# GpSimd takes every third low part of the last tile's K0 rows, and the early-row sums of the last three halves

## The edit

Of the last tile's 22 units every third (`SPLIT` + 2, + 5, ... + 20, seven in all) has its low part made by GpSimd, with a semaphore of its own (`s_kp`); VectorE makes the other fifteen. The mixes of halves 5, 6 and 7 go from VectorE to GpSimd as a plain addition: ScalarE now scales both early rows ahead of it. GpSimd's ten operations have a fixed order: mix 5, two low parts, mix 6, three low parts, mix 7, two low parts. Whoever waited for the number of low parts now waits for both semaphores (`splits_done`), or for the one that belongs to the unit (`lo_done`). The diff:

```diff
--- before.py
+++ after.py
@@ -306,6 +306,26 @@
         def k_lo(u):
 
             return k_split[(u - SPLIT) % PAIRS * 2 + 1]
+
+        def by_pool(u):
+
+            return (u - SPLIT) % PAIRS == PAIRS - 1
+
+        def splits_done(eng, n):
+
+
+            eng.wait_ge(s_kl, n - n // PAIRS)
+            if n >= PAIRS:
+                eng.wait_ge(s_kp, n // PAIRS)
+
+        def lo_done(eng, u):
+
+
+            n = u - SPLIT + 1
+            if by_pool(u):
+                eng.wait_ge(s_kp, n // PAIRS)
+            else:
+                eng.wait_ge(s_kl, n - n // PAIRS)
 
         def raw_of(n):
 
@@ -413,6 +433,8 @@
         s_xsl = sem("x0_lo_ready")
         s_kh = sem("k_hi_ready")
         s_kl = sem("k_lo_ready")
+        s_kp = sem("k_lo_by_pool")
+        s_mip = sem("mix_by_pool")
         s_un = sem("unit_done")
         s_acc = sem("first_bank_done")
         s_x1b = sem("x1_rows_ready")
@@ -612,7 +634,7 @@
             for u in range(UNITS):
                 h, k = u // KU % 2, NV + u % KU
                 if u >= SPLIT + RAWS:
-                    sp.wait_ge(s_kl, u - RAWS - SPLIT + 1)
+                    lo_done(sp, u - RAWS)
                 elif u >= SPLIT:
                     sp.wait_ge(s_un, native_done(slot_of(u)))
                 elif u >= SLOTS:
@@ -636,7 +658,7 @@
                 if m == 0:
                     sp.wait_ge(s_x1l, 12)
                 elif m == 1:
-                    sp.wait_ge(s_kl, UNITS - SPLIT)
+                    splits_done(sp, UNITS - SPLIT)
                 else:
                     sp.wait_ge(s_wl, m - 1)
                 if m == 2:
@@ -674,6 +696,33 @@
                         .then_inc(s_rows[n % RING], 16)
 
 
+            def mix(i):
+
+                pool.wait_ge(s_mig, i + 1)
+                nc.gpsimd.tensor_tensor(mix_part(i, 0), mix_part(i, 0), mix_part(i, 1), ALU.add).then_inc(s_mip, 1)
+
+            def split_k(u):
+
+                w = HALF_N[u // KU % 2]
+                pool.wait_ge(s_kh, u - SPLIT + 1)
+                if u < SPLIT + PAIRS:
+                    pool.wait_ge(s_un, native_done(2 * (u - SPLIT) + 1))
+                else:
+                    pool.wait_ge(s_un, u - PAIRS + 1)
+                nc.gpsimd.tensor_tensor(k_lo(u)[:, 0:w], slots[slot_of(u)][:, 0:w], f32(k_hi(u)[:, 0:w]),
+                                        ALU.subtract).then_inc(s_kp, 1)
+
+            pool.wait_ge(s_gf, NT)
+            mix(5)
+            split_k(SPLIT + 2)
+            split_k(SPLIT + 5)
+            mix(6)
+            split_k(SPLIT + 8)
+            split_k(SPLIT + 11)
+            split_k(SPLIT + 14)
+            mix(7)
+            split_k(SPLIT + 17)
+            split_k(SPLIT + 20)
             pool.wait_ge(s_vz, 3)
             for n in range(2 * NT):
                 pool.wait_ge(s_var, n + 1)
@@ -782,6 +831,8 @@
 
                 act.wait_ge(s_mix[max(i - 5, 0)], 32 * (i + 1 if i < 6 else 1))
                 act.wait_ge(s_gf, i // 2 + 1)
+                if i >= 5:
+                    nc.scalar.activation(mix_part(i, 0), mix_part(i, 0), ACT.Copy, scale=gate[:, i // 2, 2:3])
                 nc.scalar.activation(mix_part(i, 1), mix_part(i, 1), ACT.Copy,
                                      scale=gate[:, i // 2, 3:4]).then_inc(s_mig, 1)
 
@@ -825,7 +876,7 @@
             def split_w0():
 
                 act.wait_ge(s_raw[0], 16)
-                act.wait_ge(s_kl, UNITS - SPLIT - 4)
+                splits_done(act, UNITS - SPLIT - 4)
                 nc.scalar.copy(w_hi[0][:, 0:W0], raw_of(0)[:, 0:W0]).then_inc(s_wh0, 1)
                 nc.scalar.copy(w_hi[0][:, W0:TILE], raw_of(0)[:, W0:TILE]).then_inc(s_wh, 1)
 
@@ -1160,7 +1211,10 @@
 
 
                 t, h = i // 2, i % 2
-                v.wait()
+                if i >= 5:
+                    dve.wait_ge(s_mip, i - 4)
+                else:
+                    v.wait()
                 for j in range(2):
                     if j:
                         dve.wait_ge(s_un, KU * (i + 1))
@@ -1210,7 +1264,7 @@
 
                 cols = slice(0, W0) if begun else slice(W0, TILE)
                 dve.wait_ge(s_wh0 if begun else s_wh, 1)
-                dve.wait_ge(s_kl, UNITS - SPLIT - 2)
+                splits_done(dve, UNITS - SPLIT - 2)
                 lo_part(w_lo[0][:, cols], raw_of(0)[:, cols], f32(w_hi[0][:, cols])).then_inc(s_wl0 if begun else s_wl, 1)
 
             def cross(m):
@@ -1325,23 +1379,18 @@
             x0_lo()
             x1_lo(8)
             x1_lo(9)
-            mix(5)
             split_k(SPLIT)
             split_k(SPLIT + 1)
             for i in range(6, 8):
                 u = i * KU
                 half_done(i - 1)
-                split_k(u + 2)
-                split_k(u + 3)
-                x1_lo(2 * i - 2)
-                split_k(u + 4)
-                split_k(u + 5)
-                x1_lo(2 * i - 1)
-                split_k(u + 6)
-                split_k(u + 7)
-                mix(i)
-                for m in range(u + 8, min(u + KU + 2, UNITS)):
-                    split_k(m)
+                for m in range(u + 2, min(u + KU + 2, UNITS)):
+                    if m == u + 4:
+                        x1_lo(2 * i - 2)
+                    if m == u + 6:
+                        x1_lo(2 * i - 1)
+                    if not by_pool(m):
+                        split_k(m)
             split_w0(True)
             half_done(7)
             split_w0(False)
@@ -1604,7 +1653,7 @@
                         if k == KT - 1 and j == 0:
                             ins.then_inc(s_acc, 1)
                 else:
-                    pe.wait_ge(s_kl, u - SPLIT + 1)
+                    lo_done(pe, u)
                     pe.wait_ge(s_xsl, 1)
                     for j in range(2):
                         cols = slice(j * BANK, j * BANK + acc_width(2 * h + j))
```

## What the kernel has to compute

```python
se = sparse * w[:, :, None]                    # 5 gated fields of 128 columns
vids = jnp.einsum('bfd,fde->bfe', se[:, :4], bil_W)
p = [vids[:, i] * se[:, j] for i in range(4) for j in range(i + 1, 5)]
bil = jnp.stack(p, axis=1)
dnn_in = jnp.concatenate([se.reshape(B, -1), bil.reshape(B, -1)], axis=1)   # 512 x 1920
xc = dnn_in
for i in range(2):
    xc = dnn_in * (xc @ cross_K[i] + cross_bias[i]) + xc
h = gelu(layernorm(xc @ w1 + b1)); h = gelu(layernorm(h @ w2 + b2))
return sigmoid(h @ w3 + b3)[:, 0]
```

## Baseline

| | before |
|---|---|
| median of 3 runs | 557.73 us (556.32 to 559.97) |
| the profiled execution's own time | 557.59 us |
| its span in the trace | 555.8 us |
| granted TensorE clock, mean | 0.974 of full speed |
| TensorE matmuls busy | 524.5 us (94%) |
| VectorE busy | 329.1 us (59%) |
| ScalarE busy | 207.9 us (37%) |
| GpSimd busy | 203.1 us (37%) |

### Its profile

One profiled execution on the slowest core, in us unless ns is written; L12 is line 12 of the kernel. 1 busy time (PEld: TensorE's weight loads), 2 busy tenths in 40 slices (PEclk: granted clock), 3 DMA queues, 4 the chain that ended last, 5 costly groups with the idle time before them and its releaser, 6 DMA issues.

```text
span 555.8 us, 6581 instructions
## 1 busy us (share of the span) xinstructions
PE 524.5 (94%) x2382; PEld 356.9 (64%) x2382; DVE 329.1 (59%) x639; ACT 207.9 (37%) x374; POOL 203.1 (37%) x219
## 2 busy tenths in 40 slices
PE   3799999898999999999999889999999999999997
PEld 2445643564555554555555677788888888888885
DVE  2444668457688887776596998536446345352235
ACT  2254452335445344454415764313122132131314
POOL 6777777777777777777000000000000000000011
PEclk9588999999899999899999999999999999999999
DMA  5974569865477776777658986532432432323000
GB/s 124 286 273 128 195 218 359 314 208 178 140 260 236 243 228 201 242 234 242 198 170 306 337 282 193 151 107 71 112 101 72 131 83 76 110 57 114 1 1 0
DMA packets 61887, 97.00 MB, mean 175 GB/s; under 512 B 9479, under 2 KB 40262, under 8 KB 61855
## 3 DMA queue, kind: packets, MB, share of 16 engines
q1 hardware_dynamic: 55327, 83.20, 46.1%
q0 software_dynamic: 6528, 13.38, 8.8%
HBM read 88.69 MB, written 7.87 MB: 174 GB/s over the span
## 4 chain that ended last, share of the span: by engine, by line
PE 51%; POOL 31%; issue 11%; DVE 5%; DMA 1%; ACT 1%; POOLq 0%; SPq 0%; DVEq 0%; ACTq 0%
POOL seq L671 30%; PE pA L1710 9%; PE pA L1712 9%; PE pA L1711 9%; PE pA L1601 5%; PE pH L1601 2%; PE pT L1752 2%; PE pT L1754 2%; PE pT L1753 2%; DVE k_split L1000 2%; PE pH L1453 1%; DMA seq<-in_L_rec_item_table,idx 1%; PE pT L1433 1%; PE pM L1575 1%; POOL fv L663 1%
## 5 line engine op out<-in xcount | busy, mean ns | idle before, releaser
L671 POOL DMA_INDIRECT seq<-in_L_rec_item_table,idx x200 | 194.1, 970 | 61.0 <-issue 61.0
L681 POOL TENSOR_TENSOR spread<-spread,minus_half 128x1 f32<-128x1 f32 x8 | 4.4, 550 | 282.7 <-DVE spread L1372 282.7
L1601 PE MATMUL pA<-k_slot,x0T 128*128 128x512 f32 x220 | 98.1, 585 | 0.0
L1710 PE MATMUL pA<-x,w_hi 128*128 128x512 f32 x225 | 87.9, 391 | 0.0
L1712 PE MATMUL pA<-x,w_lo 128*128 128x512 f32 x225 | 87.6, 389 | 0.0
L1711 PE MATMUL pA<-x,w_hi 128*128 128x512 f32 x225 | 87.6, 389 | 0.0
L823 ACT CAST w_hi<-w_raw 128x1920 fp32r<-128x1920 f32 (+1 forms) x19 | 32.7, 1723 | 126.2 <-PE pA L1712 106.8
L1601 PEld LDWEIGHTS pA<-k_slot,x0T 128*128 128x128 f32 x220 | 40.6, 195 | 37.6 <-issue 35.2
L1221 DVE SCALAR_TENSOR_TENSOR xf<-pA,vec,x0T 128x512 f32<-128x512 f32 x15 | 11.3, 751 | 76.1 <-PE pA L1712 76.1
L1000 DVE TENSOR_TENSOR w_lo<-w_raw,w_hi 128x1920 fp32r<-128x1920 f32 (+1 forms) x19 | 38.9, 2046 | 19.9 <-ACT w_hi L823 19.9
L1710 PEld LDWEIGHTS pA<-x,w_hi 128*128 128x128 f32 x225 | 42.2, 188 | 9.3 <-issue 0.6
(11 more groups left out here) (233 smaller groups left out, 765.0 us busy)
## 6 DMA issues: line engine op xcount, KB each, us to landing
k_slot<-in_L_rec_cross_K SPq DMA_DIRECT2D x48, 512.0 KB, 5.0
k_slot<-in_L_rec_cross_K SPq DMA_DIRECT2D x48, 448.0 KB, 4.2
w_raw<-in_L_rec_cross_K SPq DMA_DIRECT2D x14, 960.0 KB, 5.6
early_rows<-k_slot SPq DMA_DIRECT2D x8, 512.0 KB, 2.9
w_raw<-in_L_rec_w SPq DMA_DIRECT2D x5, 768.0 KB, 4.6
early_rows<-k_slot SPq DMA_DIRECT2D x8, 448.0 KB, 2.7
seq<-in_L_rec_item_table,idx POOLq DMA_INDIRECT x200
mix_rows<-early_rows SPq DMA_DIRECT2D x6, 512.0 KB, 5.1
```

The source lines that it names most:

```text
L671: nc.gpsimd.indirect_dma_start(seq[n % RING][:, q, :], None, items, bass.IndirectOffsetOnAxis(ap=idx[:, t, s0 + q:s0 + q + 1], axis=0))\
L1601: ins = mm(accs[j], x0T[:, t, k, :], slots[slot_of(u)][:, j * BANK:j * BANK + acc_width(2 * h + j)], start=False, stop=(k == KT - 1))
L1710: mm(acc, hi, x1[:, :, 0, k, :], start=(k == 0), stop=False)
```

## Expected

The prediction took TensorE's 3.4 us idle time as all that could be won, given back by the buffer loop, plus 5.8 us for the mixes in GpSimd's ordered queue: 557.7 - 3.4 + 3.4 + 5.8 = 563.5 us, range 557 to 572.

## On the chip

The edit cost 3.7% of the run time.

The changed kernel takes 579.39 us, the median of 6 runs (578.93 to 580.75), against 558.08 us (556.32 to 559.97) for the kernel before on the same chip. The ratio is 1.0372, 95% interval 1.0351 to 1.0394: 3.7% slower. The profiled execution took 579.77 us, its span is 578.0 us.

What follows compares the result with a forecast made beforehand.

Steps and rivals of the forecast that it cites:

- What could be won: Last batch tile's split stage, 304 to 340 us: TensorE's idle time, 36.0 - 32.6 = 3.4 us, 0.6%.
- The direction, and the length of a GpSimd operation: Whole kernel slower by over 1%, chance 0.63; GpSimd operation one to two times VectorE's duration, upper end likeliest, 2.4 us.
- The mutual hold: Last tile's stage: VectorE and GpSimd also hold each other up, 10 us more, 568 us; no separate chance given.
- its loop through the three buffer pairs: Every third unit: 1.48 + 1.05 + 2.4, in all 4.9 us, against 4.4 us of matmuls; seven times 0.5 gives back 3.4.
- The order of GpSimd's queue: Last two halves' mixes, ahead of low parts TensorE wants, with ScalarE's extra product: about 2.4 us each, 4.8 us.
- The bound under the hold: Stage bounded by VectorE's and GpSimd's sum: 34.6 - 11.6 + 10 x 2.3 = 46 us, 10 us more, 568 us.

## Looking back

### Why the prediction was wrong in size

The prediction was 563.5 us, with a range of 557 to 572; the kernel took 579.39 us, for 558.08 before. The main cause of the 3.7% is twofold. About half of it is that GpSimd's operations and those of VectorE with two SBUF inputs shut each other out while both read SBUF. The other half is what the change costs without that: TensorE waits for low parts that GpSimd makes slowly and behind its mixes, and for high parts that come later since ScalarE has three more gate products. The measure of the split: with GpSimd's ten operations turned into memsets of the same order and about the same length, which read nothing, the kernel took 570.37 us, a ratio of 1.0182 to before; the change as made has 1.0372.

- **What could be won.** The prediction said at most 3.4 us, TensorE's idle time in a stage of 36 us. TensorE's idle time there was 3.4 us, so this was right, and it left little to gain. (For the case that all of it is won, 557.7 - 3.4 is 554.3 us and not the 554.5 that the prediction gives.)
- **The direction, and the length of a GpSimd operation.** It forecast slower, with 2.4 us for a subtraction of 1,024 columns. Undisturbed ones took 2.39 us, and 2.12 us for 896 columns. Both were right.
- **The mutual hold stood in the sum with nothing; it was put down only as a rival.** This is the first step that failed. In the changed kernel VectorE's low parts of 1,024 columns rose from 1,219 to 1,988 ns. With the kernel before untouched and ten unneeded GpSimd subtractions beside it, the time rose by 4.6%, to 584.06 us, and the low parts to 1,907 ns; with memsets at the same ten places it did not move (558.81 against 559.58 us, low parts 1,219 ns). The Trainium skill (SBUF — State Buffer, "Who interferes with whom") states that a VectorE instruction with two SBUF inputs contends with a GpSimd one that reads SBUF, not with one that only writes. The same page of the Trainium skill ("SBUF: two separate sides") states that the one that starts first has the shared ports for its whole instruction. The traces agree: one low part ended 0.96 us after GpSimd's subtraction, beside which it had stood for 2 us, and a VectorE subtraction with one PSUM input kept its 0.55 us.
- **A GpSimd low part was to cost 0.5 us of its loop through the three buffer pairs.** Seven of them were to give back just the 3.4 us won, net nothing. With the seven low parts alone on GpSimd the kernel took 566.42 us for 558.77, 7.65 us more. That run has both the hold and GpSimd's length, so it does not say how much of it is the loop.
- **The order of GpSimd's queue was priced at 2.4 us for each of two mixes.** This is the second step that failed. The mix of half 7 did not only take its own 2.07 us: it waited for two ScalarE products that come after the high part of a later unit, so the low part behind it started 4.8 us after its input was ready, and TensorE stood 6.8 us there (6.0 us with the memsets, so most of it is not the hold). With the two mixes moved behind one low part each, and all else left, the kernel took 573.82 us, a ratio of 1.0264.
- **The bound under the hold was a sum of busy times.** The prediction took VectorE's rest plus GpSimd's work, 46 us for the stage, and so 568 us. The stage took 58.2 us. The sum left out that VectorE also waits: it was busy for only 36.1 us of the stage, and sat idle 20.5 us for ScalarE's high parts, which in turn wait in good part for TensorE to free one of the three pairs of buffers.
- **No term for the clock.** After long stalls TensorE was granted 1.2 GHz for some matmuls, the clock of the stage was 0.85, and the same matmuls took 40.0 us for 34.2: 5.8 us of the 20.6 us that the stage grew. Not all of that need be the clock: with the low parts alone on GpSimd (566.42 us) they took 35.0 us at a clock of 1.00. The runs do not take the slow matmuls apart from the stalls, and what kind of stall brings them stays open: with the low parts alone the longest stall was 2.8 us and the clock full, with the mixes alone (565.98 us) the longest was 2.5 us and the clock 0.89. With the memsets the clock of the stage was 0.90, so slow matmuls are part of both halves of the cause.

The upper end of the range, 572 us, covers what was measured without the reads (570.37 us), but not the reads on top of it. The two halves are not exact: hold and order act on each other, the memsets are only about as long as the operations that they stand for (2.1 to 2.3 us), and TensorE then multiplies by zeros in seven units. How the half that is left divides into GpSimd's slowness, its order and ScalarE's three further products was not tried with no reads in the way. One place shows the last of these: before the first split matmul, where no GpSimd low part stands ahead, TensorE waited 0.5 us before the change, 1.3 us with the memsets, where only ScalarE's second product had come ahead, and 2.4 us in the changed kernel, where the reads of GpSimd's mix came on top.

### What to carry to other kernels

An idle GpSimd is no free VectorE: before elementwise work with SBUF inputs goes there, add at least GpSimd's duration to VectorE's own load wherever VectorE reads two SBUF operands, and look for work that only writes, or a neighbour that reads PSUM. When work moves to a queue in program order, follow for each item what the item before it waits for, not only how long that one takes. And where TensorE's idle time is the whole prize (here 3.4 us), a new stall should be priced with the slow matmuls that may follow it.

### What the runs showed of the hardware

- A GpSimd `tensor_tensor` with two float32 inputs in SBUF took 2.39 us for 128x1024 and 2.12 us for 128x896, VectorE's 1.22 and 1.09 us, about half of that. A GpSimd memset of 128x1024 took 0.96 us.
- Ten such operations that no engine in the stage waits for slowed the kernel by 4.6% (4.1 to 5.1%); thirty memsets in their places by nothing that could be measured (0.9971 to 1.0012). The first of these is more than the cost of the change itself, in which VectorE has less work.
- The hold goes both ways: GpSimd's 1,024-column subtraction was recorded with 3.38 us where VectorE was in the middle of a low part as it began.
